# A sequence of its own for each of ScalarE, VectorE and GpSimd in the first attention

**Trace summary.** The page is one execution under the profiler, slowest core; times in us unless marked ns, Lnnn a source line. Parts: engine busy times, 40 slices in busy tenths (PEclk is TensorE's granted clock), DMA queues, the critical chain, the costliest instruction groups (busy, mean ns, idle before and its releaser), DMA issues. The chain is left out here.

```text
span 1213.6 us, 22843 instructions
## 1 busy us (share of the span) xinstructions
PE 1137.9 (94%) x7043; PEld 1005.7 (83%) x7043; DVE 873.9 (72%) x2761; ACT 693.3 (57%) x1969; POOL 642.8 (53%) x659
## 2 busy tenths in 40 slices
PE   5769999999997999999999899999999989999998
PEld 4558878878886888888888788998989978879987
DVE  6789899999997766434332367577686878788857
ACT  3678978978986433222222267665565654556542
POOL 5689998989997431000000017676578676224430
PEclk9999999999999999999999999999999999999999
DMA  5755655655565306981000114343343355314434
GB/s 176 231 148 141 165 148 143 163 140 152 152 159 128 87 1 183 313 237 35 0 1 1 39 33 148 123 130 113 103 135 131 123 183 195 92 57 122 125 110 164
DMA packets 148518, 152.60 MB, mean 126 GB/s; under 512 B 23625, under 2 KB 136786, under 8 KB 148146
## 3 DMA queue, kind: packets, MB, share of 16 engines
q1 hardware_dynamic: 144994, 141.86, 40.9%
q0 software_dynamic: 3408, 9.34, 2.1%
HBM read 54.65 MB, written 46.18 MB: 83 GB/s over the span
## 5 line engine op out<-in xcount | busy, mean ns | idle before, releaser
L97 PE MATMUL bank<-wvo_hi,pc_hi_a 128*128 128x256 f32 x512 | 144.5, 282 | 4.4 <-DVE pc_lo_a L1167 4.3
L1578 ACT ACTIVATE act_g_f<-bank 128x512 f32<-128x512 f32 x64 | 38.2, 598 | 191.4 <-PE bank L99 191.4
L1639 DVE TENSOR_TENSOR hid_f<-act_g_f,bank 128x512 f32<-128x512 f32 x64 | 44.0, 687 | 143.1 <-ACT act_g_f L1578 143.1
L99 PE MATMUL bank<-wvo_hi,pc_lo_a 128*128 128x256 f32 x512 | 144.1, 281 | 0.0
L98 PE MATMUL bank<-wvo_lo,pc_hi_a 128*128 128x256 f32 x512 | 143.8, 281 | 0.0
L139 POOL TENSOR_TENSOR rstd<-mv,half 128x4 f32<-128x4 f32 x12 | 12.2, 1021 | 248.3 <-DVE mv L134 248.3
L740 ACT ACTIVATE probs_a<-bank,nbias_a,roots_a 128x128 f32<-128x128 f32 x256 | 113.9, 468 | 0.0
L97 PEld LDWEIGHTS bank<-wvo_hi,pc_hi_a 128*128 128x128 f32 x512 | 97.4, 190 | 12.3 <-DVE pc_lo_a L1167 6.7
L892 POOL TENSOR_TENSOR roots_a<-ss_a,half 128x8 f32<-128x8 f32 (+1 forms) x65 | 105.4, 1622 | 0.8 <-DVE ss_a L824 0.5
L665 PEld LDWEIGHTS bank<-k_turned_a,q_a 128*128 128x128 f32 x512 | 63.7, 192 | 47.6 <-issue 36.7
L1107 ACT ACTIVATE probs_a<-probs_a,nmin_a 128x128 f32<-128x128 f32 x256 | 99.5, 392 | 5.6 <-DVE nmin_a L1151 5.3
(11 more groups left out here) (290 smaller groups left out, 3916.9 us busy)
## 6 DMA issues: line engine op xcount, KB each, us to landing
rows_in<-blank_f SPq DMA_DIRECT2D x8, 2193.0 KB, 21.2
q_turned_a<-q_blocks_a SPq DMA_DIRECT2D x128, 128.0 KB, 2.6
k_turned_a<-k_blocks_a SPq DMA_DIRECT2D x128, 128.0 KB, 2.6
turned_a<-blocks_a SPq DMA_DIRECT2D x128, 128.0 KB, 2.6
staged<-blocks_a SPq DMA_DIRECT2D x32, 512.0 KB, 2.7
turned_a<-staged SPq DMA_DIRECT2D x128, 128.0 KB, 2.9
xs_raw_f<-rows_in SPq DMA_DIRECT2D x39, 129.0 KB
y_tok_f<-rows_out SPq DMA_DIRECT2D x4, 1024.0 KB, 9.0
```

Source lines behind the costliest of these rows:

```text
L97: nc.tensor.matmul(out, w[0], x[0], start=start, stop=False)
L99: return nc.tensor.matmul(out, w[1], x[0], start=False, stop=stop)
L1639: nc.vector.tensor_tensor(hid[:, i % 2, :], act_g[:, i % 2, :], u_bank[i % 2][:, :], ALU.mult).then_inc(sem("up_read"), 1)
```

**Old kernel.**

| | us |
|---|---|
| median of three executions | 1216.21 (1215.26 to 1221.29) |
| the profiled execution's own time | 1215.36 |
| its span | 1213.6 |
| PE busy in the span | 1137.9 (94%) |
| DVE busy | 873.9 (72%) |
| ACT busy | 693.3 (57%) |
| POOL busy | 642.8 (53%) |

**Task.**

```python
# x: (16, 128, 256), ctx: (16, 128, 128), 16 heads of 128
x = x + jnp.tanh(g_xattn[0]) * _L0_xattn_ref(_layernorm(x), ctx_1024, Wq, Wk, Wv, Wo, gq, gk)

def _L0_xattn_ref(hidden_states, encoder_hidden_states, Wq, Wk, Wv, Wo, gq, gk):
    q = rmsnorm((hidden_states @ Wq).reshape(B, Sq, H, D), gq)
    k = rmsnorm((encoder_hidden_states @ Wk).reshape(B, Skv, H, D), gk)
    v = (encoder_hidden_states @ Wv).reshape(B, Skv, H, D)
    attn = softmax(einsum('bqhd,bkhd->bhqk', q, k) / sqrt(D))
    out = einsum('bhqk,bkhd->bqhd', attn, v).reshape(B, Sq, H * D)
    return out @ Wo
```

**Patch.** A new function `placed` sorts the shared list anew for each engine. A step's place is its index in the list plus a number from a table, one number for the steps ahead of ("S", 4, 0) and one for those from there on; steps of the same kind keep their order. TensorE's table is empty, so its sequence stays. One iteration of the list in its steady part has 24 places. In the steady part ScalarE then goes Ch, EX, Qq, Kc, Th, Qc where it went Qc, Th, Qq, Ch, Kc, EX, and GpSimd goes Tl, Rp, RT/NB, KH where it went Rp, Tl, NB, RT, KH. VectorE gets two new waits.

```diff
--- before.py
+++ after.py
@@ -447,6 +447,28 @@
             order.append(("FF", 0, fed))
             fed += 1
     return order
+
+def placed(order, moved, together):
+
+
+    settled, last, keyed = order.index(("S", 4, 0)), {}, []
+    for k, step in enumerate(order[:-1]):
+        kind = together.get(step[0], step[0])
+        place = k + moved.get(kind, (0, 0))[k >= settled]
+        last[kind] = max(place, last.get(kind, place))
+        keyed.append((last[kind], k, step))
+    return [step for *_, step in sorted(keyed)] + order[-1:]
+
+
+FIRST_PLACES = {
+    "tensor": {},
+    "scalar": {"CT": (-361, 0), "Ch": (0, -4.5), "EX": (-4.9, 0.7), "Kc": (-2.9, 9.2), "Qc": (-10.8, 0), "Qq": (-6.9, 16.2), "Th": (0, -5.3), "VO": (-8.4, 44.4), "WK": (-31.5, 0), "WQ": (-27.7, -66.8), "X": (-5.1, 0)},
+    "vector": {"CN": (0, 22), "CT": (0, 33.5), "Cl": (0, -5.2), "GN": (-139.1, 0), "Kr": (0, 8.5), "LA": (0, -58.9), "LM": (0, -25.5), "LNA": (-162.4, 0), "LNB": (-4.3, 0), "LNF": (0, -35.2), "Qc": (0, -5.7), "Qr": (2.3, 11.5), "Sm": (0, 0.6), "TK": (1.4, 4.6), "TQ": (-3, 4.4), "TV": (0, -2.7), "VO": (-2.2, 58.3), "WK": (-156, 0), "X": (0, -2.5)},
+    "gpsimd": {"KH": (-10.1, -2.9), "LNA": (-282.8, 0), "LNF": (0, -28.1), "NB": (0, -0.8), "RT": (-11.9, -6), "Rp": (1.3, 0), "Tl": (0, -10.3), "WQ": (-17.5, -43.4)},
+}
 
 
 def first_attention(nc, core, block, w, a, norm, norm_after, packed, feed):
@@ -618,7 +640,7 @@
                     pe.wait_ge(sem({"Q": "q_squared", "K": "k_copied", "X": "x_split"}[old[0]]), count(*old))
                 return ring_bank[at % 3]
 
-            for name, n, i in order:
+            for name, n, i in placed(order, FIRST_PLACES["tensor"], dict.fromkeys(("K", "Q", "X"), "ring")):
                 if name == "FF":
                     fed("start", 0, *feed.inside[i])
                     continue
@@ -689,7 +711,7 @@
         @block.scalar
         def _(act):
             fed = feed.steps["scalar"](act)
-            for name, n, i in order:
+            for name, n, i in placed(order, FIRST_PLACES["scalar"], {}):
                 bank = bank_of(name, n, i)
                 if name == "FF":
                     fed("start", 0, *feed.inside[i])
@@ -760,10 +782,12 @@
         @block.vector
         def _(dve):
             fed = feed.steps["vector"](dve)
-            for name, n, i in order:
+            for name, n, i in placed(order, FIRST_PLACES["vector"], {}):
                 bank = bank_of(name, n, i)
                 p = n // 2
                 if name == "FF":
+                    if feed.inside[i][0] == "LNB":
+                        dve.wait_ge(sem("k_blocks_made"), U)
                     fed("start", 0, *feed.inside[i])
                 elif name == "LNF":
                     norm_after.statistics(dve, 0)
@@ -817,6 +841,8 @@
                                             w["gain"][:, 0:1], None, ALU.mult).then_inc(sem("q_copied_late"), 1)
                 elif name == "Kr":
                     dve.wait_ge(sem("k_copied"), n + 1)
+                    if n:
+                        dve.wait_ge(sem("k_summed"), n)
                     if n >= 2:
                         dve.wait_ge(sem("roots_ready"), n - 1)
                     for h in range(QH):
@@ -873,7 +899,7 @@
             nc.gpsimd.memset(q_sq[:, :, P:P + 1], P * EPS).then_inc(sem("eps_made"), 1)
             pool.wait_ge(sem("half_made"), 1)
             pool.wait_ge(sem("ident_made"), 1)
-            for name, n, i in order:
+            for name, n, i in placed(order, FIRST_PLACES["gpsimd"], {}):
                 p = n // 2
                 if name == "FF":
                     fed("start", 0, *feed.inside[i])
```

**Effect.** New time over old: 1.0549, so slower.

| | before | changed |
|---|---|---|
| median, us | 1216.95 | 1283.81 (1283.55 to 1286.65) |
| ratio | 1 | 1.0549, 95% interval 1.0517 to 1.0581 |
| profiled span, us | 1213.6 | 1282.0 |
| DVE busy in the span, us | 873.9 | 958.5 |
| VectorE's first and last low half of a context product (one in each of 64 units), start in us | 80.4 and 404.7 | 82.7 and 473.3 |

(The median of before is over four executions here; it was 1216.21 over three.) The kernel became 5.5% slower. The last line of the table finds the place: from the first to the last of these steps the units take 324.3 us before and 390.6 us changed, or 5.15 and 6.20 us a unit (over 63 intervals). The other 2.3 us come before the first of them, and nothing is lost behind the stage.

The account below looks back on a forecast made before the run. TensorE's work was taken to bound roughly the first 400 us. Idle time saved, 2.5 us, half of 9.8, a third of 9.0 and 1 us, made 11.5; 1216.2 less that gave 1205 us, 8 times in 10 between 1195 and 1214.

Parts of the forecast that it names:

- the change removes almost no work; it moves waits: In roughly the first 400 us, only idle time of TensorE could be gained, since the amount of work hardly changes.
- Its work bounds the stage: In roughly the first 400 us TensorE sets the time; it is busy 231.0 us of 240 between 120 and 360 us.
- a cap on the gain: From 120 to 360 us, GpSimd and VectorE, 94% busy, limit the gain to a third of TensorE's 9.0 us idle.
- The strongest way to the other side: ScalarE's later squares hold a bank, or later splits stall TensorE: 0.2 us a unit, 13 us over 64 units, near 1227 us.
- The gain from the reordering, 11.5 us: TensorE's idle time saved: 2.5 us in the opening, half of 9.8, a third of 9.0, 1 us at the end.
- TensorE's wait for the exponentials: Past the opening, TensorE's strongest wait, 19.7 us in 17 times; ScalarE's squares of Q would no longer delay the exponentials.
- VectorE's wait for the scaled K: VectorE's 20.8 us of waiting would go, its transpose moving behind the two sums; it counts only where VectorE paces.
- The opening, 2.5 us of gain: Up to 60 us, where TensorE idles 21.1 us, an earlier chain to the roots that K needs would save 2.5 us.
- the 2.4 us counted: In the opening, GpSimd's second split, 2.44 us, moves ahead of the chain to K's roots, which loses about 2.4 us.
- The added wait between the sums: One of the change's added waits, which together were to cost tenths of a us.

**Why the prediction was wrong.**

**The main cause.** The change puts VectorE's sums of squares over K beside GpSimd's large products. An instruction of these sums lasts 0.28 us alone or beside GpSimd's roots, and mostly 1.1 to 1.4 us where a large product of GpSimd is already running; all 103 long ones of the 256 end 0.14 to 0.16 us after such a product does. The 256 of them went from 63.2 to 154.3 us of busy time, VectorE had no idle time left (239.0 us busy of the 240 between 120 and 360 us, 226.5 before), and a unit took 6.20 us in place of 5.15. Two runs bracket it: with these sums alone moved, and all else as in the kernel before, it took 1298.7 us; in the changed kernel with the sums replaced by as many one-operand reductions in the same place and of about the same length, 1207.2 us. The Trainium skill, "SBUF — State Buffer", Who interferes with whom, states that a VectorE instruction with two SBUF inputs contends with a GpSimd instruction that reads SBUF and that one of at most one such input, outside the two-port modes, does not; the traces agree for the large products (1.27 us beside them against 0.275 us for the reductions).

**The step that failed** was "the change removes almost no work; it moves waits". The sum took every instruction to last as long after the move as before it. The mean of the custom instructions rose from 301 to 655 ns. The 91.1 us that this adds are more than the 66.9 us the kernel lost. That fits two things, which no run prices one by one: VectorE had idle time before (13.5 us between 120 and 360 us alone), and the new order gave a little back.

**"Its work bounds the stage"**, said of TensorE, held roughly before (with one reduction in place of the four custom instructions a unit, and nothing moved, the kernel took only 3.6 us less) and no longer after. The profile before itself showed VectorE busy for 94% of that stretch, so that 1.42 us more in a unit of 5.15 us (91.1 us over 64 units) was bound to show; the prediction used that closeness only as a cap on the gain, not as the way to a loss.

**The strongest way to the other side** was put at ScalarE's late squares or a late split, 0.2 us a unit and 1227 us. Neither the place nor the size was right: a unit lost 1.05 us. With the stretching taken away and the late squares kept the kernel is faster than before (1207.2 us), and with ScalarE's squares of Q and copy of K and VectorE's sums over Q and K back at their old places it still took 1268.8 us.

**The gain from the reordering, 11.5 us,** had the right direction and was somewhat too large. With a single reduction for the sums over K in both kernels, the new sequences take 1203.0 us against 1211.0, 8.0 us less. With four reductions a unit they take 1207.2 us against 1214.6 of the kernel before with its own sums, 7.4 us less, part of which may be the lighter sums. TensorE's wait for the exponentials, the one the sum rested on, fell from 19.7 to 6.4 us with the four reductions, and VectorE's wait for the scaled K, 20.8 us before, went.

**The opening, 2.5 us of gain,** missed. In the changed kernel the first matmul starts at 9.60 us, not 8.74, because VectorE's gain step now stands ahead of the split of the context and waits for a small load (its timeline, columns start us, us):

```profile
9.05 0.16 DVE L823 SCALAR_TENSOR_TENSOR gain<-small_a 128x1 f32<-128x1 f32 x1 [0.41 <-DMA small_a<-in_L_xattn_gk]
9.13 0.42 DVE L813 TENSOR_TENSOR ct_lo_a<-ctx_raw_a,ct_hi_a 128x256 fp32r<-128x256 f32 x1
```

GpSimd's second roots do start earlier, at 22.58 us in place of 23.79, though not by the 2.4 us counted, since they now wait 1.48 us for the sums; the first scores start at 34.24 in place of 34.42: there TensorE waits for the swap of K by DMA, and 0.2 us is left.

**The added wait between the sums** cost nothing that shows, as forecast: the custom instructions have 1.7 us of idle time before them in all, put down to ScalarE's copy.

**What to carry to other kernels.**

Before a step is moved to another place in an engine's order, look up which instruction of which engine it ran beside and which it will run beside, and price it again there: VectorE instructions with two SBUF operands against large GpSimd instructions above all. Moving a step back by itself need not bring the old time back: with VectorE's sums over K alone at their old place the changed kernel took 1287.7 us, since their neighbours had moved too. And where several engines stand at 94 to 96% busy, as here, lengthening the work of any of them can set the time, so the estimate needs a term for each, not only for the one that leads.

**What the runs showed of the hardware.**

A large GpSimd product (128x512 elements or more) holds up a VectorE custom instruction with two SBUF operands that starts behind it until it is through; the held one ends 0.14 to 0.16 us after the product does (206.50 after 206.35, 207.54 after 207.40, and so for all 103 held ones of the changed kernel). A second product close behind catches the next one, so that the four custom instructions of one unit took 2.74 us beside two products, against 0.92 us beside the roots.

It is not peculiar to the custom instruction. VectorE's subtraction of two SBUF tensors of 128x256 took 0.40 to 0.42 us by itself and 1.30 us behind a product. One with a single tensor input can be held as well: the TENSOR_SCALAR that normalises x (128x256, with its two scalars a partition), 0.39 us by itself in the changed kernel, took 1.18 us in the kernel before where a product had started 0.01 us ahead of it, and ended 0.15 us after that product (272.21 after 272.06).

Not every GpSimd instruction does so. The roots, a power over 128x8 elements that lasts 1.64 us and reads SBUF, let all four custom instructions of a unit pass at 0.28 us (237 of 256 in the kernel before). The Trainium skill, "SBUF — State Buffer", SBUF: two separate sides, says of such pairs that whoever starts first has the shared port pair for the whole instruction; by that, in a unit where the roots ran from 240.27 to 241.91 us, the first of the four would have waited until 241.91, and it ended at 241.22. Here the measurement decides: how long GpSimd's instruction lasts does not tell how long it holds VectorE up. Which part of the roots' time, if any, does, no run here shows.

VectorE's transposes and its reductions of a unit kept 0.64 to 0.72 us between 60 and 395 us of both traces, whatever GpSimd did. So did its subtraction with one input in PSUM and one in SBUF, 0.64 to 0.69 us.
